# Router logits turned by three full transposes at the end of a turn, the router moved ahead of the last four groups of q/k transposes, and its exponential ahead of the second copy of q

## The chip, the cores and the metric

The kernel runs on one core of one Trainium2 chip. The metric is the device time of one execution in microseconds (us), as the median of several runs.

## The reference, cut to what matters

An image model of one block over a batch of 32. An image of 3 x 224 x 224 is cut into 196 patches of 16 x 16, each embedded into 192 numbers; with a class token and 128 text tokens this makes 325 tokens of width 192. What follows is causal attention with 12 heads of 16 (queries and keys normalised and rotated), and then one shared and three routed experts of inner width 384:

```python
h = h + attention(layernorm(h))
x = layernorm(h)
p = sigmoid(x @ router_w + routing_bias)           # 3 experts
scores, indices = top_k(p, 2); scores = scores / scores.sum()
combine_w = (one_hot(indices, 3) * scores[..., None]).sum(-2)
h = h + expert(x, shared) + sum over e of combine_w[e] * expert(x, routed[e])
# expert(x, g, u, d) = silu(x @ g) * (x @ u) @ d
```

## The kernel before, in words

All data are float32; where precision is needed a factor is split into a high part and the rest, and two or three products are added. The 325 tokens are held as three row tiles (128, 128 and 70 rows, one column is spare) or, transposed, as 326 columns.

The work is a software pipeline over the batch. One pass of the loop is a **turn** (the function `turn` of each engine). In turn i the kernel runs the feed-forward part F of image i-1 (b3), the attention A of image i (b2), the load, norm and q/k/v L of image i+1 (b1), and embeds N patch tiles for later images (N is 2 in turns 2 to 13, which are a loop over pairs of tiles, and 1 in turn 1 and turns 14 to 28; it is 0 afterwards). The router of image i runs at the end of turn i and is used in turn i+1. Every engine has its own order of work, written out by hand, and they meet only through counting semaphores: `x.at(b, n)` is the count that x has when the nth signal of image b has come.

**TensorE, end of a turn** (lines 726 to 742): the norm's transposes of image b2 (`norm2_turn`), two of the three sums `down(3, t)`, the first two groups of q/k transposes of image b1 (`first_groups`, n = 0 and 1), `down(3, 2)`, groups n = 2 and 3 (`qk_turn`), then `router(b2)`, then groups n = 4 and 5. A group is three transposes; even groups hold q, odd ones k. The PSUM banks of the groups are KEEP_BANK = [6, 7, 2, 3, 6, 7], so groups 4 and 5 wait until groups 0 and 1 have been copied out.

**TensorE, begin of the next turn** (lines 677 to 683): twelve units k = 0 to 11, each a gate and an up product of one expert's chunk (`unit`, 18 matmuls, upper and lower half of the array side by side), and behind each unit one step of attention scores (`score`). Unit 0 writes banks 2 and 3 and waits for the copies of q/k groups 2 and 3; unit 1 writes banks 4 and 5 and waits for all sums of the image before (`summed`). Between unit 0 and score 0 stands `route_turn`: it waits for the exponential of the router's logits and for the last copy of k, and turns the 4 x 326 values into token rows by three products of a 64 x 128 block with 64 x 4 columns of the identity, each of which runs as two matmuls, six in all, into bank 7. Score 0 writes banks 0 and 1 (the router's logits are in bank 0), waits for `route_exp`, and for the 48 counts of `qk_doubled[0]`: q and k of the first pair of heads, written a second time to other partitions by three DMAs (one for q, 16 counts, two for k). Unit 2 waits for `route_seen`, since it writes bank 7.

**ScalarE** (lines 896 to 911): at the end of a turn the high parts of the norm's three blocks (`keep_high`, `xt2_hi`), then three copies of q out of PSUM, each for a group of two pairs of heads (`qt_kept`). After the first of them it issues the DMAs that double q of pairs 0 and 1 on its own DMA queue (line 907). Then comes the exponential (line 910), and with the next turn the first tanh (line 827).

**VectorE** (lines 1303 to 1310): `low_part`, sum 5, the low parts of the norm (`norm2_low`, three times, `xt2_lo`), and then the three copies of k (`keep_k`, line 1178, `kt_kept`). With the next turn (lines 1241 to 1256): sums 6 and 7 of the image before (line 1075, three instructions), `gate` and `up` of unit 0, and then `route_sum` (line 1208: it reads the turned logits, adds 1, and signals `route_seen`) and the picks.

**SyncE** (lines 381 to 400) issues DMAs in order: the copy of the residual, the four loads of the next image's rows (`load_hidden`, lines 355 to 358), then for each of the three groups, behind the copies of k and q, the doublings (`double_group`); for group 0 only those of k, lines 368 and 369. Then come the stores.

**GpSimd** masks the probabilities and computes the norms' roots; the change does not touch it.

Of the kernel before, what the change touches and what calls it, by code (L numbers as in the profile page):

```python
# [28 lines left out]
P = 128  # L29
# [40 lines left out]
KEEP_BANK = [6, 7, 2, 3, 6, 7]  # L70
XT_BANK, YT_BANK, EMBED_BANK, ROUTER_BANK, ROUTE_BANK, PROJ_BANK = 6, 4, 2, 0, 7, 0
SPLIT_PARTS = len(SPLIT_AT) - 1
# [23 lines left out]
def build(nc, kept_rows, xp, x_first, txt, w_tok, bias, w_a, w_b, w_ffn, w_route, w_down, b_router, rot_cos, rot_sin,  # L96
          mask, identity, out):
    with ExitStack() as ctx:
# [218 lines left out]
        def _(sp):  # L317
# [63 lines left out]
            def turn(i, at, N, D, T, L, A, F):  # L381
# [7 lines left out]
                if T:  # L389
                    load_hidden(b0, at)  # L390
                if L:
                    for g in range(GROUPS):
                        double_group(g, b1, g > 0)
# [30 lines left out]
        def _(pe):  # L424
# [46 lines left out]
            def unit(k, b, at, D, A):  # L471
# [11 lines left out]
                elif k == 1:  # L483
                    if later(b):
                        pe.wait_ge(summed.sem, summed.at(b - 1, SUMS))
                elif k == 2:
                    if A:
                        pe.wait_ge(qt_kept.sem, qt_kept.at(b + 1, GROUPS))
                    pe.wait_ge(route_seen.sem, route_seen.at(b, 1))
                else:  # L490
                    pe.wait_ge(h_ready.sem, h_ready.at(b, k - 2))
# [7 lines left out]
            def score(n, b, F):  # L499

                p = n // 2
                if n:
                    pe.wait_ge(exp_done.sem, exp_done.at(b, n))
                elif F:
                    pe.wait_ge(route_exp.sem, route_exp.at(b - 1, 1))
                if n % 2 == 0:
                    pe.wait_ge(qk_doubled[p].sem, qk_doubled[p].at(b, 48))
                score_products(n, 0)
# [143 lines left out]

            def route_turn(b, A):

                pe.wait_ge(route_exp.sem, route_exp.at(b, 1))
                if A:
                    pe.wait_ge(kt_kept.sem, kt_kept.at(b + 1, GROUPS))
                for t in range(TILES):
                    last = mm(ps[:, ROUTE_BANK, t * P:t * P + R_COLS], route_e[0:H, t * P:(t + 1) * P], ident[0:H, 0:R_COLS],
                              True, True)  # L660
                last.then_inc(route_turned.sem, 1)
# [13 lines left out]
            def turn(i, at, N, D, T, L, A, F):  # L675
                b0, b1, b2, b3 = i + 2, i + 1, i, i - 1
                for k in range(UNITS):
                    if F:
                        unit(k, b3, at, D, A)
                        if k == 0:  # L680
                            route_turn(b3, A)
                    if A:
# [43 lines left out]
                if L:  # L726
# [5 lines left out]
                    down(3, 2, b3)  # L732
                    for n in range(2, 4):
                        qk_turn(n, b1, at, N)
                if not L:
# [4 lines left out]
                if L:  # L740
                    for n in range(4, 2 * GROUPS):
                        qk_turn(n, b1, at, N)

            def start_qk_turn(n, b):
# [58 lines left out]
            for n in range(4, 2 * GROUPS):  # L803
                start_qk_turn(n, 1)
            router(0)
            pe.wait_ge(s_ffn_high, SPLIT_PARTS)
            pe.wait_ge(s_ffn_split, SPLIT_PARTS)
# [3 lines left out]
        def _(act):  # L811
# [18 lines left out]
            def exp(n, b, bank=0):  # L830
# [5 lines left out]
                else:  # L836
                    dst, src = probs[:, p:p + 2, P_MID:P_COLS], ps[:, bank:bank + 2, 0:COLS1]
                nc.scalar.activation(dst, src, ACT.Exp, scale=ATTN_SCALE / ROOT_GAIN ** 2).then_inc(exp_done.sem, 1)  # L838

            def keep_high(h, dst, bank, turned, b, done):  # L840
# [4 lines left out]
            def turn(i, at, N, D, T, L, A, F):  # L845
# [53 lines left out]
                if L:  # L899
                    for g in range(GROUPS):  # L900
                        act.wait_ge(qk_turned.sem, qk_turned.at(b1, 2 * g + 1))
                        twice = shaped(ps[:], [[0, 2], [1, COLS]], KEEP_BANK[2 * g] * 512)
                        copy(qt[:, 2 * g:2 * g + 2, :], twice).then_inc(qt_kept.sem, 1)
                        if g == 0:
                            act.wait_ge(qt_kept.sem, qt_kept.at(b1, 1))
                            for m in range(2):
                                act.dma_start(f32(qt[1 - m:P:2, m, :]), f32(qt[m:P:2, m, :])).then_inc(qk_doubled[m].sem, 16)
                if A:
                    act.wait_ge(router_done.sem, router_done.at(b2, 1))
                    nc.scalar.activation(route_e[0:R_COLS, 0:COLS], ps[0:R_COLS, ROUTER_BANK, 0:COLS], ACT.Exp, scale=-1.0,  # L910
                                         bias=router_bias[:, 0:1]).then_inc(route_exp.sem, 1)

# [76 lines left out]
            for j in range(BLOCKS):  # L989
                keep_high(j, xt2[:, j, 0, :], N2_BANK[j], n2_turned, 0, xt2_hi)  # L990
            start_keep_q(1, 1)
            start_keep_q(2, 1)
            act.wait_ge(router_done.sem, router_done.at(0, 1))
            act.wait_ge(s_halve, 1)
            nc.scalar.activation(route_e[0:R_COLS, 0:COLS], ps[0:R_COLS, ROUTER_BANK, 0:COLS], ACT.Exp, scale=-1.0,
                                 bias=router_bias[:, 0:1]).then_inc(route_exp.sem, 1)
            turns(act, turn)
# [48 lines left out]
        def _(dve):  # L1046
# [193 lines left out]
            def turn(i, at, N, D, T, L, A, F):  # L1240
                b0, b1, b2, b3 = i + 2, i + 1, i, i - 1
                if F and later(b3):
                    if D:
                        sum_up(6, b3 - 1)
                    sum_up(7, b3 - 1)
                for k in range(UNITS):
                    if F:
                        gate(k, b3)
                        up(k, b3)
                        if k == 0:  # L1250
                            route_sum(b3)
                            for n in range(3):
# [219 lines left out]
```

## Time and profile before

| what | value |
|---|---|
| median of 3 runs | 1612.2 us (1610.06 to 1612.52) |
| the profiled execution's own time | 1611.11 us |
| its span, first to last instruction | 1609.1 us |
| TensorE busy | 1577.0 us, 98% of the span |
| VectorE busy | 1204.8 us, 75% |
| ScalarE busy | 882.5 us, 55% |
| GpSimd busy | 410.4 us, 26% |
| mean granted TensorE clock | 0.995 |

All durations come from the one profiled execution; its time is 2.0 us above its span and 1.1 us below the median. PE is TensorE's matmuls, PEld its weight loads, DVE is VectorE, ACT ScalarE, SP SyncE; a q behind a name is the engine's queue of DMA issues. A timeline row gives start and duration in us from the span's start, engine, line, operation, tiles written and read, shapes and how many instructions the row holds; in brackets the idle time ahead of it and what ended it. Line 426 is the helper of every matmul, 429 that of float32 transposes, 626 that of the q/k transposes, and 813 that of ScalarE's copies, so groups are told apart by their tiles. Ends of matmuls are modelled, so starts are the better mark.

### The profile page before, as it was taken

What the parts mean: (1) busy time and instruction counts of PE and PEld (TensorE: products, weight loads), DVE (VectorE), ACT (ScalarE), POOL (GpSimd) and SP (SyncE); (2) the same over time, 40 slices, a digit from 0 to 9 for tenths busy, and PEclk for the clock granted to TensorE, in tenths of its full rate; (3) what the DMA queues carried; (4) which work ended last, traced back from release to release, by engine and by line L of the source; (5) the groups of instructions that cost most, each with busy time, mean ns of one, the idle gap of its engine ahead of it and who ended that gap; (6) DMA issues with size and microseconds to landing.
All of it is one profiled execution on the core that took longest, in us unless ns stands there. A gap on an engine that the chain in (4) does not pass through costs nothing.

```text
span 1609.1 us, 46516 instructions
## 1 busy us (share of the span) xinstructions
PE 1577.0 (98%) x16632; PEld 1487.4 (92%) x16632; DVE 1204.8 (75%) x3383; ACT 882.5 (55%) x1896; POOL 410.4 (26%) x647
## 2 busy tenths in 40 slices
PE   6899999999999999999999999999999999999999
PEld 6699999999999999999999999999999999998998
DVE  6777787777877777877778877778877778877765
ACT  4555554556645565555566555566555566555552
POOL 1332321232311323212233212323212323212320
PEclk8999999999999999999999999999999999999999
DMA  6211221111211112111111111111111111111110
GB/s 218 74 39 59 69 69 36 48 61 62 69 48 45 54 61 69 55 44 43 49 53 57 47 42 39 50 50 57 51 39 39 48 50 57 53 38 33 36 33 13
DMA packets 75381, 86.80 MB, mean 54 GB/s; under 512 B 12720, under 2 KB 64328, under 8 KB 75208
## 3 DMA queue, kind: packets, MB, share of 16 engines
q1 hardware_dynamic: 64776, 65.45, 11.9%
q10 hardware_dynamic: 10560, 20.74, 3.9%
q8 instruction: 29, 0.48, 0.1%
q14 instruction: 16, 0.13, 0.0%
HBM read 32.44 MB, written 12.51 MB: 28 GB/s over the span
## 4 chain that ended last, share of the span: by engine, by line
PE 81%; DVE 11%; DMA 3%; issue 2%; ACT 1%; SPq 1%; POOL 0%; DVEq 0%; POOLq 0%
PE ps L426 74%; PE ps L429 5%; DMA kt<-kt 3%; DVE rotated L1166 2%; DVE xt L1106 1%; DVE o L1075 1%; PE ps L626 1%; DVE stats L1095 1%; DVE qk_split L1171 1%; DVE rotated L1138 1%; DVE kt L1178 1%; DVE h L1199 1%; SPq L368 0%; DVE rms L1150 0%; DVE mean_var L1100 0%
## 5 line engine op out<-in xcount | busy, mean ns | idle before, releaser
L426 PE MATMUL ps<-xt,wf 64*128 64x326 f32 x6912 | 598.0, 316 | 0.0
L426 PEld LDWEIGHTS ps<-xt,wf 64*128 64x128 f32 x6912 | 536.9, 186 | 3.4 <-issue 0.8
L426 PE MATMUL ps<-w_down_s,ht 128*128 128x192 f32 (+1 forms) x2304 | 413.8, 329 | 0.0
L426 PEld LDWEIGHTS ps<-w_down_s,ht 128*128 128x128 f32 (+1 forms) x2304 | 351.0, 174 | 14.5 <-issue 0.2
L1052 DVE SCALAR_TENSOR_TENSOR gated<-tanh_g,ps 128x326 f32<-128x326 f32 x384 | 188.7, 491 | 117.6 <-ACT tanh_g L827 116.4
L820 ACT ACTIVATE rows<-h,rstd 128x192 f32<-128x192 f32 (+2 forms) x279 | 151.1, 564 | 211.4 <-POOL rstd L1022 206.6
L838 ACT ACTIVATE probs<-ps 128x792 f32<-128x792 f32 (+1 forms) x384 | 254.3, 663 | 22.6 <-PE ps L426 22.5
L1011 POOL TENSOR_TENSOR probs<-probs,causal 128x512 f32<-128x512 f32 x192 | 228.9, 1192 | 132.0 <-ACT probs L838 132.0
L827 ACT ACTIVATE tanh_g<-ps 128x326 f32<-128x326 f32 x384 | 170.2, 443 | 157.7 <-PE ps L426 156.2
L1005 POOL TENSOR_TENSOR probs<-probs,causal 69x140 f32<-69x140 f32 x192 | 89.2, 465 | 480.0 <-ACT probs L838 479.9
L1058 DVE TENSOR_TENSOR ht<-gated,ps 128x326 f32<-128x326 f32 x384 | 190.1, 495 | 13.2
L1106 DVE TENSOR_TENSOR xt<-ps,xt 128x326 fp32r<-128x326 f32 x224 | 98.8, 487 | 94.7 <-ACT xt L813 94.7
L426 PE MATMUL ps<-wa_hi,xt 128*128 128x288 f32 (+3 forms) x576 | 163.0, 302 | 2.6 <-DVE xt L1106 2.6
L1016 POOL TENSOR_TENSOR rstd<-mean_var,power 128x3 f32<-128x3 f32 x64 | 12.6, 197 | 533.1 <-DVE mean_var L1100 533.1
L426 PE MATMUL ps<-qt,kt 64*128 64x326 f32 (+2 forms) x1152 | 139.7, 261 | 5.7 <-DMA kt<-kt 5.5
L813 ACT ACTIVATE rotated<-ps 128x384 f32<-128x384 f32 x96 | 47.2, 491 | 160.5 <-PE ps L426 160.5
L426 PE MATMUL ps<-wb,xt 128*128 128x288 f32 (+3 forms) x576 | 119.2, 289 | 0.0
L426 PEld LDWEIGHTS ps<-qt,kt 64*128 64x128 f32 (+1 forms) x1152 | 104.1, 168 | 10.0 <-DMA kt<-kt 6.1
L1075 DVE SCALAR_TENSOR_TENSOR o<-ps,route,o 128x192 f32<-128x192 f32 (+1 forms) x288 | 104.5, 408 | 11.0 <-PE ps L426 10.1
L426 PE MATMUL ps<-probs,v_ones 128*32 128x198 f32 (+2 forms) x2304 | 109.9, 333 | 1.3
L426 PEld LDWEIGHTS ps<-probs,v_ones 128*32 128x32 f32 (+1 forms) x2304 | 68.3, 110 | 42.0 <-issue 5.9
L426 PEld LDWEIGHTS ps<-wa_hi,xt 128*128 128x128 f32 (+1 forms) x576 | 101.5, 176 | 3.8 <-issue 1.4
(105 smaller groups left out, 2012.2 us busy)
## 6 DMA issues: line engine op xcount, KB each, us to landing
kt<-kt SPq DMA_DIRECT2D x384, 40.8 KB, 1.8
x_s<-in_xp ACTq DMA_DIRECT2D x40, 384.0 KB, 3.2
qt<-qt SPq DMA_DIRECT2D x132, 81.5 KB, 1.9
residual<-h SPq DMA_DIRECT2D x31, 288.0 KB, 2.4
out<-o SPq DMA_DIRECT2D x32, 192.0 KB
qt<-qt ACTq DMA_DIRECT2D x60, 81.5 KB, 2.8
kept_rows<-embed_rows SPq DMA_DIRECT2D x44, 96.0 KB, 1.7
h<-kept_rows SPq DMA_DIRECT2D x30, 95.2 KB
```

The costliest lines, as they stand in the source:

```text
L426: return nc.tensor.matmul(dst, lhs, rhs, start=first, stop=last)
L429: return nc.tensor.transpose(dst, src, ident[0:n, 0:n])
L813: return nc.scalar.activation(dst, src, ACT.Copy)
L820: return nc.scalar.activation(dst, src, ACT.Identity, bias=coef[:, 3, t:t + 1], scale=coef[:, 0, t:t + 1])
L827: nc.scalar.activation(tanh_g[:, k % 2, :], ps[:, GATE[k % 3], 0:COLS], ACT.Tanh, scale=0.5).then_inc(tanh_done.sem, 1)
L838: nc.scalar.activation(dst, src, ACT.Exp, scale=ATTN_SCALE / ROOT_GAIN ** 2).then_inc(exp_done.sem, 1)
L1005: nc.gpsimd.tensor_tensor(d, d, shaped(causal[0:REAL2], [[0, 2], [1, COLS2]]), ALU.mult).then_inc(masked.sem, 1)
L1011: nc.gpsimd.tensor_tensor(d, d, shaped(causal[:], [[0, 2], [0, 2], [1, P]]), ALU.mult).then_inc(masked.sem, 1)
L1052: v.scalar_tensor_tensor(out=gated[:, k % 2, :], in0=tanh_g[:, k % 2, :], scalar=1.0, in1=ps[:, GATE[k % 3], 0:COLS], op0=ALU.add, op1=ALU ...
L1058: v.tensor_tensor(ht[:, k, :], gated[:, k % 2, :], ps[:, UP[k % 3], 0:COLS], ALU.mult).then_inc(h_ready.sem, 1)
L1075: last = v.scalar_tensor_tensor(out=o[0:c, t, :], in0=d, scalar=route[0:c, 6, t, e - 1:e], in1=o[0:c, t, :], op0=ALU.mult, op1=ALU.add)
L1106: v.tensor_tensor(dst, ps[:, bank, 0:COLS], f32(hi), ALU.subtract).then_inc(low.sem, 1)
```

## The change: what it does, and its diff

On TensorE, `router(b2)` now stands directly behind `down(3, 2)`, ahead of q/k groups 2 to 5. `route_turn` leaves the place between unit 0 and score 0 and stands at the end of the turn, behind group 5; it is now three transposes of a 128 x 128 block each, and writes bank 1 in place of bank 7. Score 0 waits for `route_seen` (VectorE has read bank 1) in place of `route_exp`, and unit 2 for the last copy of k in place of `route_seen`. On ScalarE the exponential stands between the first and the second copy of q, and the DMAs that double q of pairs 0 and 1 are gone from it. SyncE issues these two, behind `load_hidden` and a wait for the first copy of q, ahead of the first doubling of k. On VectorE `route_sum` stands ahead of `gate` of unit 0. The same is done once at the start, for image 0.

```diff
-XT_BANK, YT_BANK, EMBED_BANK, ROUTER_BANK, ROUTE_BANK, PROJ_BANK = 6, 4, 2, 0, 7, 0
+XT_BANK, YT_BANK, EMBED_BANK, ROUTER_BANK, ROUTE_BANK, PROJ_BANK = 6, 4, 2, 0, 1, 0
...
                 if L:
+                    sp.wait_ge(qt_kept.sem, qt_kept.at(b1, 1))
+                    for m in range(2):
+                        double_q(m)
                     for g in range(GROUPS):
                         double_group(g, b1, g > 0)
...
                 elif k == 2:
                     if A:
                         pe.wait_ge(qt_kept.sem, qt_kept.at(b + 1, GROUPS))
-                    pe.wait_ge(route_seen.sem, route_seen.at(b, 1))
+                        pe.wait_ge(kt_kept.sem, kt_kept.at(b + 1, GROUPS))
...
                 elif F:
-                    pe.wait_ge(route_exp.sem, route_exp.at(b - 1, 1))
+                    pe.wait_ge(route_seen.sem, route_seen.at(b - 1, 1))
...
-            def route_turn(b, A):
+            def route_turn(b):
 
                 pe.wait_ge(route_exp.sem, route_exp.at(b, 1))
-                if A:
-                    pe.wait_ge(kt_kept.sem, kt_kept.at(b + 1, GROUPS))
                 for t in range(TILES):
-                    last = mm(ps[:, ROUTE_BANK, t * P:t * P + R_COLS], route_e[0:H, t * P:(t + 1) * P], ident[0:H, 0:R_COLS],
-                              True, True)
+                    last = turned(ps[:, ROUTE_BANK, t * P:(t + 1) * P], route_e[:, t * P:(t + 1) * P], P)
                 last.then_inc(route_turned.sem, 1)
...
                     if F:
                         unit(k, b3, at, D, A)
-                        if k == 0:
-                            route_turn(b3, A)
                     if A:
                         score(k, b2, F)
...
                     down(3, 2, b3)
-                    for n in range(2, 4):
-                        qk_turn(n, b1, at, N)
...
                 if A:
                     router(b2)
                 if L:
-                    for n in range(4, 2 * GROUPS):
+                    for n in range(2, 2 * GROUPS):
                         qk_turn(n, b1, at, N)
+                if A:
+                    route_turn(b2)
...
                     for g in range(GROUPS):
+                        if g == 1 and A:
+                            route_up(b2)
                         act.wait_ge(qk_turned.sem, qk_turned.at(b1, 2 * g + 1))
                         twice = shaped(ps[:], [[0, 2], [1, COLS]], KEEP_BANK[2 * g] * 512)
                         copy(qt[:, 2 * g:2 * g + 2, :], twice).then_inc(qt_kept.sem, 1)
-                        if g == 0:
-                            act.wait_ge(qt_kept.sem, qt_kept.at(b1, 1))
-                            for m in range(2):
-                                act.dma_start(f32(qt[1 - m:P:2, m, :]), f32(qt[m:P:2, m, :])).then_inc(qk_doubled[m].sem, 16)
-                if A:
-                    act.wait_ge(router_done.sem, router_done.at(b2, 1))
-                    nc.scalar.activation(route_e[0:R_COLS, 0:COLS], ps[0:R_COLS, ROUTER_BANK, 0:COLS], ACT.Exp, scale=-1.0,
-                                         bias=router_bias[:, 0:1]).then_inc(route_exp.sem, 1)
+                elif A:
+                    route_up(b2)
...
+                if F:
+                    route_sum(b3)
                 for k in range(UNITS):
                     if F:
                         gate(k, b3)
                         up(k, b3)
                         if k == 0:
-                            route_sum(b3)
                             for n in range(3):
                                 route_pick(n, b3)
```

`route_up(b)` is the wait for `router_done` and the exponential of line 910, unchanged.

## Rows read from the trace of the kernel before

**Rows 1.** The page, busy time of the engines

```profile
PE 1577.0 (98%) x16632; PEld 1487.4 (92%) x16632; DVE 1204.8 (75%) x3383; ACT 882.5 (55%) x1896; POOL 410.4 (26%) x647
```

**Rows 2.** Waits of PE, 120 to 1590 us: us in total, times, longest

```profile
PE ps L426 <- DMA kt<-kt: 5.5, 16, 0.8
```

**Rows 3.** Timeline of PE, end of turn 12 and begin of turn 13 (two embedded tiles)

```profile
666.26 0.74 PE L626 MATMUL ps<-ident_r,qk_split 128*128 128x128 f32 x6
666.83 1.07 PE L426 MATMUL ps<-xt,wr 128*4 128x326 f32 x6
667.74 0.59 PE L626 MATMUL ps<-ident_r,qk_split 128*128 128x128 f32 x6
668.26 1.63 PE L426 MATMUL ps<-xt,wf 64*128 64x326 f32 x18
669.73 0.50 PE L426 MATMUL ps<-ident,route_e 64*128 64x4 f32 x4
...
670.27 0.39 PE L426 MATMUL ps<-xt,wf 64*128 64x326 f32 x1
```

**Rows 4.** Timeline of DVE, the same stretch

```profile
665.12 1.29 DVE L1106 TENSOR_TENSOR xt<-ps,xt 128x326 fp32r<-128x326 f32 x3
666.34 1.57 DVE L1178 CAST kt<-ps 128x652 fp32r<-128x652 f32 x2
668.37 0.84 DVE L1178 CAST kt<-ps 128x652 fp32r<-128x652 f32 x1 [0.47 <-PE ps L626]
669.13 1.05 DVE L1075 SCALAR_TENSOR_TENSOR o<-ps,route,o 128x192 f32<-128x192 f32 x3
670.41 0.49 DVE L1052 SCALAR_TENSOR_TENSOR gated<-tanh_g,ps 128x326 f32<-128x326 f32 x1 [0.23 <-ACT tanh_g L827]
...
671.35 0.16 DVE L1208 TENSOR_SCALAR route<-ps 128x9 f32<-128x9 f32 x1
```

**Rows 5.** Timeline of ACT, the same stretch

```profile
666.23 1.12 ACTq L907 DMA_DIRECT2D qt<-qt  x2
667.47 1.37 ACT L813 ACTIVATE qt<-ps 128x652 fp32r<-128x652 f32 x2 [1.26 <-PE ps L626]
668.73 0.51 ACT L910 ACTIVATE route_e<-ps,router_bias 4x326 f32<-4x326 f32 x1
```

**Rows 6.** Timeline of PE, the last turn, where the router waits for DVE

```profile
1576.14 1.05 PE L426 MATMUL ps<-xt,wr 128*4 128x326 f32 x6 [0.86 <-DVE xt L1106]
```

**Rows 7.** Timeline of DVE, the last turn

```profile
1574.69 1.30 DVE L1106 TENSOR_TENSOR xt<-ps,xt 128x326 fp32r<-128x326 f32 x3 [2.73 <-ACT xt L813]
```

**Rows 8.** Timeline of PE, a boundary with one embedded tile

```profile
1101.35 1.07 PE L426 MATMUL ps<-xt,wr 128*4 128x326 f32 x6
...
1104.24 0.72 PE L426 MATMUL ps<-ident,route_e 64*128 64x4 f32 x6
1105.20 0.45 PE L426 MATMUL ps<-qt,kt 64*128 64x326 f32 x4 [0.24 <-DMA kt<-kt]
1105.49 1.00 PE L426 MATMUL ps<-xt,wf 64*128 64x326 f32 x10
```

**Rows 9.** Timeline of DVE, the same boundary

```profile
1099.75 1.29 DVE L1106 TENSOR_TENSOR xt<-ps,xt 128x326 fp32r<-128x326 f32 x3
```

**Rows 10.** Chain that ended last, the same boundary: start, us, what

```profile
1102.32 2.84 DMA kt<-kt
```

**Rows 11.** PE: nine float32 transposes of the attention output

```profile
1127.59 1.15 PE L429 MATMUL ps<-ident,y_cols 128*128 128x128 f32 x9
```

**Rows 12.** Timeline of PE: first value products of turn 13

```profile
687.62 0.76 PE L426 MATMUL ps<-probs,v_ones 128*32 128x326 f32 x8
```

**Rows 13.** The same after the boundary of rows 8

```profile
1122.54 0.76 PE L426 MATMUL ps<-probs,v_ones 128*32 128x326 f32 x8
```

**Rows 14.** DMA packets by queue, 1103.25 to 1103.80: packets, MB, share

```profile
q1 hardware_dynamic: 59, 0.05, 28.1%
```

**Rows 15.** The same, 1103.80 to 1104.35

```profile
q10 hardware_dynamic: 10, 0.01, 5.9%
```

More of the change, by code:

```diff
@@ L805, in _ @@
             router(0)
+            route_turn(0)
             pe.wait_ge(s_ffn_high, SPLIT_PARTS)
@@ L838, in exp, with route_up @@
                 nc.scalar.activation(dst, src, ACT.Exp, scale=ATTN_SCALE / ROOT_GAIN ** 2).then_inc(exp_done.sem, 1)
+            def route_up(b):
+                act.wait_ge(router_done.sem, router_done.at(b, 1))
+                nc.scalar.activation(route_e[0:R_COLS, 0:COLS], ps[0:R_COLS, ROUTER_BANK, 0:COLS], ACT.Exp, scale=-1.0,
+                                     bias=router_bias[:, 0:1]).then_inc(route_exp.sem, 1)
             def keep_high(h, dst, bank, turned, b, done):
@@ L992, in _ @@
             start_keep_q(2, 1)
-            act.wait_ge(router_done.sem, router_done.at(0, 1))
             act.wait_ge(s_halve, 1)
-            nc.scalar.activation(route_e[0:R_COLS, 0:COLS], ps[0:R_COLS, ROUTER_BANK, 0:COLS], ACT.Exp, scale=-1.0,
-                                 bias=router_bias[:, 0:1]).then_inc(route_exp.sem, 1)
+            route_up(0)
             turns(act, turn)
```

## The prediction

> **What bounds the kernel now.** I read the page first, then PE's waits, then the timelines of the engines at the seam between two turns, where all edits lie. PE is busy for 98% of the span [rows 1], so what lengthens its path lengthens the kernel. Between 120 and 1590 us only one wait of PE recurs, 16 times, on the doublings of k [rows 2]. One seam after a turn with two embedded tiles (there are 12 such) is in rows 3 to 5, one with a single tile in rows 8 to 10 (18 of this kind, after turns 1 and 14 to 30). The reader is to see that DVE arrives almost together with PE. It ends the norm's low parts at 665.12 + 1.29 = 666.41, copies k three times until 669.21, and does three sums until 670.18; unit 1, which waits for these sums, starts at 670.27 [rows 3, 4]. DVE's one idle piece there is 0.47 us, waiting for the last group of k transposes. So DVE has half a microsecond to give between 666.4 and 670.2, and no more.
>
> **Router first.** It needs all low parts of the norm, ready at 666.41. In the last turn, where nothing covers this, the low parts end at 1574.69 + 1.30 = 1575.99 and the router starts at 1576.14, 0.15 us later [rows 6, 7]. So it now starts at 666.56. The groups n = 2 and 3, which started at 666.26 [rows 3], filled this time. PE idles for 0.30 us. Behind the router (0.91 us from its start to the next group, 666.83 to 667.74) group 2 starts at 667.47 and group 3 is in PSUM 0.59 us later, at 668.06 [rows 3].
>
> **DVE's copies of k.** The first is unchanged (666.34 to 667.18). The second followed at once; now it waits until 668.10 (the third copy started 0.04 us after its transposes' end, 668.33 to 668.37). A copy alone takes 0.84, one that follows 0.73 more (two in 1.57) [rows 4]: they end at 668.94 and 669.67, where the last ended at 669.21. The old 0.47 us of idle time is used up, and 0.46 is new. The sums end 0.97 after the copies, as before (669.21 to 670.18): 670.64.
>
> **route_sum ahead of gate.** It takes 0.16 us, of which a predecessor's end covers 0.08 (it began at 671.35, `up` ended at 671.43): 670.72 [rows 4]. PE saw the sums' end 0.09 us later (670.18 to 670.27), so score 0, which now waits for `route_seen`, starts at 670.81. Queued behind this wait are score 0 and all units. Score 0 needs 0.29 us to the next unit (1105.20 to 1105.49) [rows 8]: unit 1 starts at 671.10 instead of 670.27.
>
> **PE's own part and ACT.** Six route products went between unit 0 and score 0; with score 0, partly side by side, they took 669.73 to 670.27, against 0.29 for the score alone: 0.25 us less. Three float32 transposes come in at the end, 1.15 / 9 each, 0.38 us together [rows 11]. Twelve q/k transposes in 1.1 us (0.52 to 0.57 for six) bring PE to about 668.55, the three to 668.9. Unit 0 then waits for the second copy of k, 668.94 + 0.09 = 669.03, and takes 1.47 (668.26 to 669.73), to 670.50: covered by the wait until 670.81. The exponential now runs at 666.56 + 1.07 = 667.63 to 668.14, and pushes the second copy of q (about 0.7 us, two in 1.37) to 668.85 and the third to 669.55 [rows 5]. The third was never urgent: it ended at 668.84, and SP gets to its doublings several DMAs later. The second ends just under the copy of k; if it took 0.2 us more, unit 0 would move by 0.1, still covered. The two issues of 1.12 us that leave ACT lay in its idle time (1.26 us, ended by PE) and give nothing.
>
> **SP and the DMAs.** The last issue of `load_hidden` lies well before, so SP issues the two doublings of q from 666.23 to 667.35, as ACT did [rows 5]. Those of k, due at 667.18 with the first copy of k, slip by 0.2 us. At the single-tile seam the second doubling of k, issued at 1102.32, landed 2.84 us later, at 1105.16, and released score 0 at 1105.20 [rows 8, 10]. There low parts end at 1101.04 [rows 9], the router starts at 1101.19, and by the same steps (670.81 - 666.56 = 4.25) `route_seen` releases score 0 at 1105.44, which covers the landing with 0.28 us to spare. Nor does the two-tile seam suffer: 667.39 + 0.51 + 2.84 = 670.74 at worst.
>
> Of 1103.25 to 1103.80 SP's queue has all 59 packets; ACT's queue comes back only after that, with 10 [rows 14, 15]. So what was left of ACT's doublings stood behind SP's packets already, and I take it that the order in the DMA engines stays: loads, q, k. The Trainium skill ("DMA: Bandwidth & Descriptors", section "Queues, rings and completion order") has a rule that speaks against the move: each DMA engine goes round-robin between the queues' rings, packet by packet. By that rule q on ACT's queue passes the loads, and on SP's queue it stands in front of k; that is rival (c), and it would make the sum about 5 us larger.
>
> **The sum.** From unit 1 to the first value product the single-tile seam takes 1122.54 - 1105.49 = 17.05 us [rows 8, 13]. Turn 13 takes 687.62 - 670.27 = 17.35 [rows 3, 12]: it started unit 1 with the halves of the array out of step, and gave 0.30 back. From the new start, in step, it is 671.10 + 17.05 = 688.15, 0.53 later than 687.62. At the single-tile seam unit 1 goes from 1105.49 to 1101.19 + 4.54 = 1105.73: 0.24. What follows in a turn waits on PE's own progress and is shifted with it. So 12 x 0.53 + 18 x 0.24 = 6.4 + 4.3. In the last turn no q/k transposes hide the exponential: PE waits 0.51 and transposes 0.38, less the products' 0.5: 0.4. Of the start I take nothing: score waits for other things there. Sum: +11.1 us. The profiled execution took 1611.11, 1.1 us under the median of 1612.2; I put the sum on the median: 1623.3 us.
>
> Bounds for what no row shows: the gaps of signals (0.04 to 0.15) may each be off by 0.1, and there are three in the chain, so 0.2 a seam on 30 seams, 6 us either way. At the low end score 0 follows unit 0 directly, unit 1 at 670.79 and +0.22 in two-tile turns, and landings bind the rest: +3 us.
>
> **Rivals.**
> (a) *The tail of DVE is not late, only PE's own order counts:* score 0 follows unit 0 (the low end above), 1612.2 + 3 = 1615. It needs route_seen at 670.4 or earlier, 0.3 us before my chain; against it, every link of that chain is a measured row. 0.10.
> (b) *Faster:* the middle copy of k stays hidden, unit 0 starts when PE is ready (668.9 at the latest, or 668.75 with quicker transposes), score 0 at 670.22 to 670.37, and in the single-tile turns k lands before PE asks. Unit 1 then comes at 670.5 to 670.65, no loss after 17.05 us against 687.62, and in the 18 other turns at about 1105.15, 0.35 less each: 6 us, 1606. For it: the 16 waits are on landings, and the products leave the path. It decides at DVE's sums: they would have to end by 670.1 although a copy in front of them starts 0.9 us later. 0.08.
> (c) *The doublings land late:* on one queue q's packets stand ahead of k where they did not before. The 10 packets of ACT's queue take up to 0.55 us [rows 15]; I price it at 0.5: the landing moves from 1105.16 to 1105.66, score 0 from 1105.44 to 1105.70, 0.26 more in 18 turns, 4.7 us: 1628. It decides from a landing 0.28 us later on. 0.12.
> (d) *DVE falls behind in the units:* `gate` of unit 0 follows unit 0, now 0.77 later (it started 2.15 after the unit [rows 3, 4]); unit 3 and later ones wait for `up` of two units before. PE is later as well, so the distance stays; if it shrinks by 0.2, 30 x 0.2 = 6 us more: 1629. 0.08.
>
> **How the numbers follow.** A measurement here can tell about 0.2% (3.2 us) from no change. The forecast has 0.62, its own range 1617 to 1629. Faster by over 0.2%: (b), 0.08. Within 0.2% (up to 1615.4): most of (a), 0.08. Slower: the rest, 0.84. The range leaves out (b) and the ends of (c) and (d): 1614 to 1631.
>
> **What would show it.** Right, step by step: a gap in PE of 0.3 us ahead of the router, ended by the low parts (L1106); the middle copy of k (L1178) with idle time ahead of it, ended by PE's transposes, and none before the last; the three sums ending about 0.45 us later against the router's old place; score 0 released by route_sum instead of a DMA; the list of waits led by DVE on PE's side with some 20 us over the run, and the granted clock still at 1.00. Wrong: score 0 still released by the doublings (then (c)), or unit 0 starting right behind the transposes with score 0 behind it without a wait (then (a) or (b)), or a wait for `up` ahead of units 5 to 7 (then (d)).

## The result, and the profile after

The changed kernel takes **1624.8 us** (median of 4 runs, 1623.9 to 1626.0), the kernel before, run beside it, 1611.1 (4 runs, 1606.9 to 1612.5): a ratio of 1.0088, interval 1.0069 to 1.0107. The forecast was 1623.3 us, range 1614 to 1631, slower. The profiled execution took 1623.88 with a span of 1621.9; before it was 1611.11 with 1609.1, so the span grew by 12.8 us.

The page after, busy time of the engines:

```profile
PE 1583.4 (98%) x16536; PEld 1474.0 (91%) x16536; DVE 1197.2 (74%) x3383; ACT 878.1 (54%) x1896; POOL 410.3 (25%) x647
```

No engine's sum shows where 12.8 us went: PE is busy 6.4 us longer, and its share is what it was [rows 1]. The waits of PE, 120 to 1600 us, show that the recurring wait has changed hands (before it was the doublings, 16 times, 5.5 us [rows 2]):

```profile
PE ps L429 <- DVE kt L1177: 5.2, 26, 0.2
...
PE ps L429 <- DMA kt<-kt: 0.2, 1, 0.2
PE ps L429 <- DVE route L1207: 0.2, 1, 0.2
```

The seam after turn 12, the one of rows 3 to 5. PE:

```profile
674.58 1.05 PE L429 MATMUL ps<-xt,wr 128*4 128x326 f32 x6
675.47 1.11 PE L629 MATMUL ps<-ident_r,qk_split 128*128 128x128 f32 x12
676.41 0.55 PE L432 MATMUL ps<-ident,route_e 128*128 128x128 f32 x3
677.15 1.62 PE L429 MATMUL ps<-xt,wf 64*128 64x326 f32 x18 [0.19 <-DVE kt L1177]
678.86 0.45 PE L429 MATMUL ps<-qt,kt 64*128 64x326 f32 x4
679.14 0.70 PE L429 MATMUL ps<-xt,wf 64*128 64x326 f32 x6
```

DVE:

```profile
673.14 1.29 DVE L1105 TENSOR_TENSOR xt<-ps,xt 128x326 fp32r<-128x326 f32 x3
674.35 0.83 DVE L1177 CAST kt<-ps 128x652 fp32r<-128x652 f32 x1
676.10 1.58 DVE L1177 CAST kt<-ps 128x652 fp32r<-128x652 f32 x2 [0.93 <-PE ps L629]
677.60 1.05 DVE L1074 SCALAR_TENSOR_TENSOR o<-ps,route,o 128x192 f32<-128x192 f32 x3
678.57 0.15 DVE L1207 TENSOR_SCALAR route<-ps 128x9 f32<-128x9 f32 x1
```

ACT:

```profile
675.67 0.53 ACT L842 ACTIVATE route_e<-ps,router_bias 4x326 f32<-4x326 f32 x1 [1.45 <-PE ps L429]
676.10 1.28 ACT L812 ACTIVATE qt<-ps 128x652 fp32r<-128x652 f32 x2
```

The reader is to see the chain: router at 674.58; DVE's idle 0.93 us, ended by PE's transposes; two copies of k, three sums and route_sum back to back until 678.57 + 0.15 = 678.72; score 0 at 678.86, 0.14 later. PE shows no wait ahead of score 0 here, because unit 0 starts late and its last matmuls end close to it (677.15 + 1.62 = 678.77); experiment 4 settles which of the two held it. As the ends of matmuls are modelled, they hide waits. The weight loads of the same seam (PEld) show three, ahead of the router, of unit 0 and of score 0:

```profile
674.55 0.70 PEld L429 LDWEIGHTS ps<-xt,wr 128*4 128x4 f32 x6 [0.31 <-issue]
677.12 1.39 PEld L429 LDWEIGHTS ps<-xt,wf 64*128 64x128 f32 x18 [0.40 <-ACT qt L812]
678.85 0.26 PEld L429 LDWEIGHTS ps<-qt,kt 64*128 64x128 f32 x4 [0.35 <-issue]
```

Counted from the router's start (before, with its new start put at 666.56, by the prediction's steps):

| | forecast | two-tile | single-tile |
|---|---|---|---|
| second copy of k ends | 2.38 | 2.36 | |
| unit 0 | 2.47 | 2.57 | 2.58 |
| sums end | 4.08 | 4.07 | |
| score 0 | 4.25 | 4.28 | 4.29 |
| unit 1 | 4.54 | 4.56 | 4.58 |
| first value product | 21.59 | 21.61 | 21.63 |

The two-tile column is from the rows above (unit 1: 679.14 - 674.58), the other from a single-tile seam:

```profile
1111.64 1.07 PE L429 MATMUL ps<-xt,wr 128*4 128x326 f32 x6
...
1115.93 0.45 PE L429 MATMUL ps<-qt,kt 64*128 64x326 f32 x4
1116.22 1.00 PE L429 MATMUL ps<-xt,wf 64*128 64x326 f32 x10
```

and the last row from the first value products of turn 13, 696.19 - 674.58:

```profile
696.19 0.74 PE L429 MATMUL ps<-probs,v_ones 128*32 128x326 f32 x6
```

Where the span went, from router to router in both traces: the router of turn 0 starts at 74.82, was 74.11 (+0.7); the first turn 50.31 against 48.75 (+1.6); turn 1 +0.2; the 12 two-tile turns 598.01 against 591.54 (+6.5); the other 17 turns 815.29 against 811.93 (+3.4); from the last router to the end +0.5. Together 12.8. (These are the stretches from one router to the next; the 12 are those that begin with a two-tile seam.)

### The profile page after: what moved, and what is told of

It is laid out like the page before. It is cut to its first block, busy times and chain, and to the rows that moved or that the text cites. A ratio compares the mean times of both kernels' runs of the same rounds, so it can differ in the third digit from the quotient of the medians.

```text
span 1621.9 us, 46320 instructions
## 1 busy us (share of the span) xinstructions
PE 1583.4 (98%) x16536; PEld 1474.0 (91%) x16536; DVE 1197.2 (74%) x3383; ACT 878.1 (54%) x1896; POOL 410.3 (25%) x647
## 4 chain that ended last, share of the span: by engine, by line
PE 92%; DVE 4%; issue 1%; ACT 1%; DMA 1%; POOL 0%; SPq 0%; DVEq 0%; ACTq 0%; POOLq 0%
PE ps L429 83%; PE ps L432 6%; PE ps L629 2%; DVE o L1074 1%; DMA kt<-kt 1%; DVE kt L1177 1%; DVE xt L1105 0%; DVE rotated L1165 0%; DVE qk_split L1170 0%; DVE stats L1094 0%; DMA probs<-in_x_first 0%; ACT wf L812 0%; DVE rotated L1137 0%; DVE h L1198 0%; POOL rstd L1017 0%
## 5 line engine op out<-in xcount | busy, mean ns | idle before, releaser
L429 PEld LDWEIGHTS ps<-xt,wf 64*128 64x128 f32 x6912 | 525.2, 187 | 13.6 <-ACT qt L812 11.0
L429 PE MATMUL ps<-qt,kt 64*128 64x326 f32 (+2 forms) x1152 | 122.4, 259 | 2.7 <-DMA kt<-kt 0.2
L1074 DVE SCALAR_TENSOR_TENSOR o<-ps,route,o 128x192 f32<-128x192 f32 (+1 forms) x288 | 104.5, 409 | 11.0 <-PE ps L429 10.2
L429 PEld LDWEIGHTS ps<-qt,kt 64*128 64x128 f32 (+1 forms) x1152 | 92.9, 169 | 13.4 <-issue 7.3
```

The source lines that it names most:

```text
L429: return nc.tensor.matmul(dst, lhs, rhs, start=first, stop=last)
L1074: last = v.scalar_tensor_tensor(out=o[0:c, t, :], in0=d, scalar=route[0:c, 6, t, e - 1:e], in1=o[0:c, t, :], op0=ALU.mult, op1=ALU.add)
```

## The experiments

Ten kernels ran, each timed beside the kernel before on its chip.

**1. The doublings of q on SP's queue alone** (e1_q_on_sp), in the kernel before:

```
# SP, ahead of k's doublings
+ sp.wait_ge(qt_kept.sem, qt_kept.at(b1, 1))
+ for m in range(2): double_q(m)
# ACT, behind the first copy of q
- for m in range(2): act.dma_start(... qt ...)
```

> The kernel before with one part of the change alone: the doublings of q for pairs 0 and 1 leave ACT's queue and stand on SP's, ahead of those of k. Theory (the loss comes from DVE's tail behind the early router, the order in the DMA engines stays loads, q, k): landing of the second doubling of k unchanged in single-tile turns, 0.2 us later at most in two-tile turns; time within 2 us of before. Rival (q on SP's queue now stands in front of k and lands the doublings 0.5 us later): score 0 0.5 us later in 16 or more single-tile seams, +8 us or more, since nothing covers the landing there.

Measured: 1612.9 us (10 runs) against 1612.3 (28 runs), ratio 1.0002 (0.999 to 1.0015). The second doubling of k landed 3.7 to 4.0 us behind the router in 14 of the 17 single-tile seams with loads, as before; once it came at 3.5, and twice late, at 4.7 and 5.6 (the kernel before has one such, at 4.4). So rival (c) is rejected in this kernel, and nothing of the 13 us comes from the queue. One thing was not as I had read it. The second copy of q in ACT's timeline, at the seam with its router at 666.76:

```profile
666.71 0.72 ACT L816 ACTIVATE qt<-ps 128x652 fp32r<-128x652 f32 x1 [0.57 <-PE ps L629]
```

It starts 0.05 us ahead of the router; before it started 0.64 behind it (667.47 against 666.83 [rows 3, 5]). ACT's own two DMA issues had held it, although the row named PE. It gains no time, since nobody waits for it there.

**2. Full transposes alone** (e2_transposes), in the place of the route products of the kernel before:

```
- last = mm(ps[:, ROUTE_BANK, t*P:t*P+R_COLS], route_e[0:H, ...], ident[0:H, 0:R_COLS], True, True)
+ last = turned(ps[:, ROUTE_BANK, t*P:(t+1)*P], route_e[:, t*P:(t+1)*P], P)
```

> The kernel before with one part alone: the three route products (six matmuls of 64 x 128 by 4 columns) become three full 128 x 128 transposes, in their old place between unit 0 and score 0 and in the old bank 7. Theory: they cost 0.38 us in place of some 0.5, and the halves of the array stay in step; two-tile seams gain 0 to 0.2 us each, the others wait for the doublings as before; time 0 to 3 us below before. Rival (full transposes are dearer than the small products, and the change lost by them): +0.3 us a seam, +9 us.

Measured: 1610.8, ratio 0.9991 (0.9979 to 1.0002), the same time. Unit 1 starts 3.75 us behind the router of a two-tile seam, not 3.44, and yet the first value product comes at 20.79 in both, and the 12 turns take 591.62 against 591.54. So a unit 1 that starts with the halves of the array out of step at 3.44 is worth what one in step is worth at 3.76: the 0.3 us of the prediction's sum. A unit 1 is to be compared by that, not by its start alone.

**3. The changed kernel with the router behind groups 2 and 3 again** (e3_after_router_late), and the exponential behind the second copy of q:

```
- if A: router(b2)
- if L: for n in range(2, 2*GROUPS): qk_turn(n, b1, at, N)
+ if L: for n in range(2, 4): qk_turn(n, b1, at, N)
+ if A: router(b2)
+ if L: for n in range(4, 2*GROUPS): qk_turn(n, b1, at, N)
# ACT:  if g == 1 and A  ->  if g == 2 and A
```

> The changed kernel with one part undone: q/k groups 2 and 3 stand ahead of the router again, and the exponential behind the second copy of q; route transposes stay at the end of the turn, score 0 still waits for route_seen. Theory: the wait ahead of the router goes, DVE's second copy of k follows the first at once, DVE's three sums end 3.35 us after the router's start as before, and PE is held by its own order: exponential until 1.9, groups 4 and 5 and three transposes until about 2.35, unit 0 until 3.8, unit 1 at about 4.1 after the router's start. That is 0.2 us a seam less than the changed kernel (4.56 - 0.27 = 4.29 in two-tile turns, 4.41 in single-tile ones against the same mark), -5 us, so some 8 us above before. Rival (the early router costs nothing, score 0's wait for route_seen is what counts): same time as the changed kernel.

Measured: 1621.2 (7 runs), ratio 1.0049 (1.0034 to 1.0064): about 4 us under the changed kernel. In the trace the 12 two-tile turns have 0.6 us less than there, the 17 others 2.0, and the span is 2.7 us shorter. So with the router back in its place only a small part of the 12.8 us returns, where 5 were expected, although the tail of DVE is early again (`route_seen` at 3.43 behind the router, 4.15 in the changed kernel): now PE's own order holds score 0, with the transposes at the end of the turn and unit 0 behind them. Unit 0 was to start sooner than it does, and the reason can be read off inside this kernel. A seam inside the loop:

```profile
674.14 1.07 PE L429 MATMUL ps<-xt,wr 128*4 128x326 f32 x6
...
675.83 0.55 PE L432 MATMUL ps<-ident,route_e 128*128 128x128 f32 x3 [0.18 <-ACT route_e L845]
676.72 1.62 PE L429 MATMUL ps<-xt,wf 64*128 64x326 f32 x18 [0.35 <-DVE kt L1180]
```

and one of the last turns, which stand behind the loops:

```profile
1543.93 1.07 PE L429 MATMUL ps<-xt,wr 128*4 128x326 f32 x6
...
1545.62 0.55 PE L432 MATMUL ps<-ident,route_e 128*128 128x128 f32 x3 [0.18 <-ACT route_e L845]
1546.09 1.62 PE L429 MATMUL ps<-xt,wf 64*128 64x326 f32 x18
```

Up to the transposes both go alike. Then unit 0 starts 2.58 us behind the router in the loop and 2.16 behind it outside. The last copy of k, which the profile names, is not what holds it: outside the loop that copy ends at 1546.31 (1545.47 + 0.84 in DVE's timeline), behind the start of unit 0. PE's own work at the end of a loop's turn (registers, the branch) costs nothing while matmuls are queued in front of it; a wait for another engine just ahead of the branch takes these away, and 0.42 us lie open.

**4. route_sum ahead of sums 6 and 7** (e4_after_route_sum_first), in the changed kernel:

```
+ if F: route_sum(b3)
  if F and later(b3):
      if D: sum_up(6, b3 - 1)
      sum_up(7, b3 - 1)
- if F: route_sum(b3)
```

> The changed kernel with route_sum ahead of DVE's sums 6 and 7 of the image before, nothing else. Theory (score 0 waits for route_seen at the end of DVE's tail, 4.28 us after the router's start): route_seen comes 1 us earlier, score 0 then follows unit 0 at about 4.05, and unit 1 comes at 4.3 to 4.35 in place of 4.56: -0.2 to -0.25 us a seam, -6 to -7 us. Rival (score 0 waits for something else, such as the doublings): no gain in single-tile turns, at most -3 us.

Measured: 1617.8 (10 runs), ratio 1.0034 (1.0022 to 1.0046). PE, with its router at 670.27:

```profile
672.85 1.62 PE L429 MATMUL ps<-xt,wf 64*128 64x326 f32 x18 [0.19 <-DVE kt L1177]
674.27 0.38 PE L429 MATMUL ps<-qt,kt 64*128 64x326 f32 x4
674.49 1.62 PE L429 MATMUL ps<-xt,wf 64*128 64x326 f32 x18
```

and DVE, route_sum:

```profile
673.30 0.16 DVE L1207 TENSOR_SCALAR route<-ps 128x9 f32<-128x9 f32 x1
```

Unit 0 stands where it did (2.58), and score 0 and unit 1 come 0.28 and 0.34 us earlier, at 4.00 and 4.22, with score 0 behind unit 0 without a gap; its weight loads no longer wait either. So in the changed kernel it is route_seen, the end of DVE's tail, that holds score 0, as the prediction had it. The 12 two-tile turns take 3.7 us less than in the changed kernel and the 17 others 3.5.

**5. Experiment 3 with each loop body written twice** (e5_late_unrolled), so that every second seam has no branch:

```
- with engine.Fori(0, DOUBLE_TURNS) as j: turn(j + double, ...)
+ with engine.Fori(0, DOUBLE_TURNS // 2) as j:
+     for m in range(2): turn(2*j + (double + m), ...)
# the same for the single-tile turns
```

> The kernel of e3 (changed kernel, router behind groups 2 and 3 again) with the bodies of both turn loops written twice and half as many passes, so that every second seam has no branch. In e3 unit 0 starts 2.59 us after the router in looped turns and 2.16 in the three unlooped ones. Theory (PE's sequencer cannot run ahead of the wait for the exponential, so the loop's register and branch work lies open behind it): unit 0 at 2.16 in the seams without a branch, score 0 there at about 3.65 where the doublings have landed, -0.2 to -0.35 us in some 13 seams, -3 us against e3. Rival (unit 0 waits for a copy of q or k): unit 0 at 2.59 everywhere, no gain.

Measured: 1693.1, ratio 1.05 (1.0478 to 1.0523). The seams without a branch confirm experiment 3's reading:

```profile
176.13 1.07 PE L432 MATMUL ps<-xt,wr 128*4 128x326 f32 x6
...
178.30 1.62 PE L432 MATMUL ps<-xt,wf 64*128 64x326 f32 x18
```

Unit 0 is at 2.17, and the turn from router to router takes 49.51 us where the same turn of experiment 3 took 49.99 (most of its two-tile turns took 49.90). But the seams with a branch are lost. PE behind one of them, then the waits of PE over the whole run, then the instruction queue:

```profile
231.59 2.81 PE L432 MATMUL ps<-xt,wf 64*128 64x326 f32 x18 [3.70 <-issue]
```

```profile
PE ps L432 <- issue: 52.5, 17, 4.2
```

```profile
q8 instruction: 151, 2.47, 0.6%
```

Seventeen stalls of up to 4.2 us, 52.5 us in all, ended by nothing but PE's own issue, and five times the packets on the instruction queue (29 in the changed kernel). That the longer body no longer stays where PE fetches it from fits this; it was not tested by itself. The granted clock over the run was 0.969 against 0.994, which takes part of the rest: unit 0 behind the stall needs 2.81 us instead of 1.62.

**6. Loads of hidden rows in pieces** (e6_spread), in the kernel before. Each of the four loads (127, 69, 59 rows and the rest of the text) is cut into a multiple of 16 rows and the rest:

```
+ def spread(dst, src, n, done):
+     for a, z in ((0, n // 16 * 16), (n // 16 * 16, n)):
+         sp.dma_start(dst[a:z], src[a:z]).then_inc(done, 16)
- sp.dma_start(h0[1:P, 0, :], batch_rows[..., 0:P-1, :]).then_inc(hidden_loaded.sem, 16)
+ spread(h0[1:P, 0, :], batch_rows[..., 0:P-1, :], P - 1, hidden_loaded.sem)
# the same for the three others; signals count 64 a batch
```

> The kernel before with each of the four loads of hidden rows (127, 69, 59, 69 rows) cut into two DMAs, one with a multiple of 16 rows and one with the rest; nothing of the change. In the kernel before 16 waits of PE are on the last doubling of k, which lands about 3.9 us after the router in single-tile turns while the loads trickle on SP's queue. Theory: the loads end some 4 us earlier, the doublings land at about 2.9 as in the last turn without loads, score 0 in single-tile turns moves from 3.9 to 3.2, and 0.3 to 0.4 us a turn come back in 17 turns: -5 to -7 us against before. Rival (the landing is late for another reason, or SP gets behind with four more issues): no gain, or a loss.

Measured: 1606.9 (8 runs), ratio 0.997 (0.9957 to 0.9983). The last doubling lands 2.85 us behind the router of single-tile turns instead of 3.9, and PE's waits on it, 120 to 1590 us, fall from 16 to 2:

```profile
PE ps L432 <- DMA kt<-kt: 2.1, 2, 1.2
```

The 17 turns take 807.9 against 811.9. So the doublings did bind the kernel before, in the single-tile turns. The two waits that are left, 0.9 and 1.2 us, are late landings in two of the last three turns; the second was followed by 3.4 us at the lower granted clock (0.51 over 1533.6 to 1537.0). Without them the 17 turns would take about 804 us. SP shows the other side: four issues of text rows take 2.01 us together, where in the kernel before one alone has a median of 1.76. First SP's timeline, then the line of the kernel before (durations in ns, least, median, most):

```profile
1094.35 2.01 SPq L354 DMA_DIRECT2D h<-in_txt  x4
```

```profile
L358 SPq DMA_DIRECT2D h<-in_txt x30: 1647/1760/2477, 70.1 to 1482.3; - x30
```

**7. The same loads in the changed kernel** (e7_after_spread; the same edit).

> The changed kernel with the loads cut in two as in e6. Theory (in the changed kernel score 0 waits for route_seen, no longer for the doublings): the doublings land 1 us earlier, and score 0 stays at 4.28 after the router's start; within 2 us of the changed kernel. Rival (the doublings still decide, in the single-tile turns at least): -4 us or more against the changed kernel.

Measured: 1625.1, ratio 1.0086 (1.0066 to 1.0106). The doublings land at 3.06, and score 0 stays at 4.29: no gain. After the change, in the single-tile turns too, DVE's tail decides and not a landing, but for the one wait of 0.2 us in the list after the change.

**8. Experiments 6 and 2 together** (e8_spread_transposes), in the kernel before.

> The kernel before with the cut loads of e6 and the full route transposes in place of e2: the part of the change that was not dearer, with the wait taken away that hid it. Theory: unit 1 at 3.57 to 3.75 after the router in all seams; as e6, to 1 us better: 1604 to 1607. Rival (the skewed start with the small products is as good): same as e6.

Measured: 1605.9 (6 runs) against 1612.2, ratio 0.9958 (0.9944 to 0.9972): the fastest of all, ahead of both kernels. Unit 1 starts in step 3.75 us behind the router in all seams. The 17 turns take 804.1 us, 7.9 less than before and 3.8 less than with experiment 6 alone. Those 3.8 us are not the transposes' work: they are the two late landings in the profile of experiment 6. From the routers 14 to 28 a turn takes 47.67 to 47.71 us in both, with unit 1 at 3.46 skewed there and at 3.75 in step here. By the medians the two differ by 1.0 us, and their intervals overlap. The rival expectation, that the skewed start with the small products is as good, is what the turns show.

**9. The early router alone** (e9_early_router): in the kernel before, the router ahead of groups 2 to 5 and the exponential ahead of the second copy of q; products, doublings and route_sum stay.

```
# PE
- for n in range(2, 4): qk_turn(n, b1, at, N)
  if A: router(b2)
- for n in range(4, 2*GROUPS): qk_turn(n, b1, at, N)
+ for n in range(2, 2*GROUPS): qk_turn(n, b1, at, N)
# ACT, the exponential at g == 1 of the q copies
```

> The kernel before with one part alone: router ahead of q/k groups 2 to 5 and the exponential ahead of the second copy of q; route products small and between unit 0 and score 0 as before, doublings of q on ACT. Theory (the early router costs PE a wait for the low parts and delays DVE's second copy of k, for which unit 0 waits): unit 0 at about 2.45 to 2.5 after the router's start, unit 1 at about 4.45 to 4.5; against the old mark 4.2 in two-tile turns (effective 3.66 before) and 4.3 in the others (4.2 before): 12 x 0.5 + 18 x 0.1 to 0.15, +8 to +9 us above before, two thirds of the whole loss. Rival (the loss comes from the wait for route_seen and the transposes at the end): at most +3 us.

Measured: 1632.6 (4 runs) against 1611.8, ratio 1.0132 (1.0115 to 1.0149): **slower than the whole change**, and the expectation missed it by 12 us. The seam with its router at 376.12:

```profile
376.12 1.06 PE L426 MATMUL ps<-xt,wr 128*4 128x326 f32 x6
...
378.63 1.63 PE L426 MATMUL ps<-xt,wf 64*128 64x326 f32 x18 [0.51 <-DVE kt L1180]
...
380.62 0.39 PE L426 MATMUL ps<-xt,wf 64*128 64x326 f32 x1
```

its first value product, and PE's waits of 120 to 1600 us:

```profile
397.98 0.76 PE L426 MATMUL ps<-probs,v_ones 128*32 128x326 f32 x8
```

```profile
PE ps L426 <- DVE kt L1180: 15.2, 30, 0.5
```

Unit 1 stands at 4.50, as I had expected. But the first value product comes 21.86 behind the router, 17.36 from unit 1 and not 17.05: the halves are out of step in all 30 seams. I had compared unit 1 by its start and left out what experiment 2 had just shown. The single-tile seams lose it in full, since in the kernel before they start unit 1 in step. The 12 turns take 600.9 (+9.4) and the 17 others 819.1 (+7.2). The rest of the change (transposes in step at the end, no products between unit 0 and score 0, route_sum ahead of gate) therefore wins back 5 to 8 us (medians of 1632.6 against 1624.8 and 1625.7, spans of 1628.4 against 1621.9 and 1623.6).

**10. The changed kernel once more** (e10_after_again), for its start.

> The changed kernel once more, beside e9 on the same chip, so that the two can be compared directly and the start's share can be read in a second profile. Theory: 1.0088 of before again, and the first turn (router 0 to router 1) near 50.3 us against 48.75 in the kernel before, with 10.2 us at the lower clock level in it where before had 6.8. Rival (the start's loss was chance): the first turn below 49.5.

Measured: 1625.7 (4 runs), ratio 1.0091 (1.0074 to 1.0108); the first turn takes 49.92 us, where the first profile had 50.31 and the kernel before 48.75. The loss of the change is the same to 1 us. The first turn lies between what the two theories of the start gave. The time at the lower clock level that was expected in it, 10.2 us, began ahead of the router; behind the router it was 7.1 us in the first profile and is 6.3 here. What that means is told below, under the start.

## Why the prediction was right

**The tail of DVE.** This is the forecast's chain, and it held link by link: the second copy of k ends at 2.36 (2.38), the sums at 4.07 (4.08), score 0 at 4.28 (4.25), unit 1 at 4.56 (4.54). DVE's 0.47 us of idle time ahead of the last copy [rows 4] has become 0.93 ahead of the middle one. Experiment 4 shows that score 0 waits for the end of this tail, and experiments 3 and 9 that the early router is what makes it late (`route_seen` at 3.43 without it, the sums at 4.08 with it alone). It is not the whole loss: with `route_seen` early again in either of two ways, 1.0034 (experiment 4) and 1.0049 (experiment 3) are left.

**0.53 and 0.24 us a seam.** Measured 6.5 / 12 = 0.54 and (3.4 + 0.2) / 18 = 0.20. The comparison through the first value product, with 0.30 us for the skew, is what made these right; experiment 2 shows the 0.30 by itself, and experiment 9 what becomes of a forecast without it. The 0.20 is a mean, and in part luck: the turn behind the late landing of the kernel before lost nothing (-0.3 us), and the one behind router 30, which has no loads and so no landing to wait for, lost 0.7; twelve turns between (routers 16 to 27) lost 0.19 each.

**Unit 0 at 2.47, measured 2.57.** I had it wait for the second copy of k alone. That copy ends at 676.10 + 0.84 = 676.94, and unit 0 starts 0.21 behind it, where I had put 0.09; in experiment 3, where this copy is over long before, it starts no sooner. The missing term is the end of the loop's turn in PE's own sequence, 0.42 us when it lies open, here mostly hidden behind the wait for k: in the last turns, which have no branch, unit 0 starts at 2.51, 0.14 to 0.15 behind the copy. Of the 0.12 that were missing, 0.06 are thus the gap of the signal and 0.06 the branch. Unit 0 does not decide in the changed kernel, so the sum did not feel it; in experiment 3 it did.

**"The two issues that leave ACT give nothing."** Right in time, wrong in reason: they lay not in idle time but held the second copy of q for 0.7 us (experiment 1).

**"Some 20 us" of waits for DVE on PE's side.** This sign did not come as written. The list has 5.2 us, all for copies of k, and score 0's wait for route_sum stands in it once. The wait is real (experiment 4) but hidden by the modelled ends of the matmuls; in the seam above the weight loads show 0.35 us of it, put down to "issue", and only they show the 0.31 ahead of the router, where 0.30 was forecast. The waits of weight loads put down to "issue" come to 22.8 us over the stretch of that list, and to 6.7 in the kernel before.

**The start, taken as nothing.** This is the mis-sized term: the first turn grew by 1.6 us in the first profile and by 1.2 in the second (49.92). PE at the start, after:

```profile
74.82 1.79 PE L429 MATMUL ps<-xt,wr 128*4 128x326 f32 x6 [0.83 <-DVE xt L1105]
77.29 0.90 PE L432 MATMUL ps<-ident,route_e 128*128 128x128 f32 x3 [0.68 <-ACT route_e L842]
78.12 2.81 PE L429 MATMUL ps<-xt,wf 64*128 64x326 f32 x18
```

and before:

```profile
74.11 1.79 PE L426 MATMUL ps<-xt,wr 128*4 128x326 f32 x6 [0.83 <-DVE xt L1106]
75.83 2.54 PE L426 MATMUL ps<-xt,wf 64*128 64x326 f32 x18
```

Here the last groups of transposes already stand ahead of the router, so nothing hides the exponential: unit 0 starts 3.30 us behind the router instead of 1.72, with 0.68 of open wait and 0.83 for the transposes. Yet the growth of the turn goes with the granted clock. Here is the first turn, router 0 to router 1, before, after and in experiment 8 (window and its length, busy time of PE, PEld, DVE, ACT and POOL, then PEclk, DMA share, GB/s):

```profile
74.11:122.86 48.75, 48.71 (x507) 45.60 (x507) 36.25 (x103) 26.46 (x58) 12.72 (x20) 0.96 0.14 48
74.82:125.13 50.31, 49.48 (x499) 45.68 (x500) 35.93 (x103) 26.32 (x58) 12.69 (x20) 0.93 0.13 43
76.90:126.73 49.83, 49.79 (x504) 45.94 (x505) 36.34 (x103) 26.43 (x58) 12.70 (x20) 0.94 0.13 43
```

Length times clock is 46.8 us in all three. In these stretches the clock stands at 0.50, the lower of its two levels (1.2 GHz), for 3.8 us before and 7.1 after, and at 1.00 otherwise; 18 matmuls of unit 0 take 2.81 us at the lower level and 1.62 at the upper. A microsecond at half the clock counts for half a microsecond of such work. In all twelve traces the first turn less half of its time at the lower level is 46.7 to 46.9 us, whichever the order. So the +1.6 and +1.2 us go with time at the lower level, and in this reckoning 0.2 us at most is left for the order of work. Whether the new order brings that time is not shown: the six kernels with `route_turn` at the start's end have 6.3 to 7.2 us of it, of the six others five have 3.3 to 3.9, but experiment 8, which has the old order, has 6.2 and needs 49.8 us. The first router itself starts anywhere from 73.9 to 76.9 us in these twelve traces, and at 74.8 and 76.8 in the two profiles of the changed kernel itself, so the +0.7 there is not shown to be the change's. Without the start the span grew by 10.5 us, where the sum had 11.1.

**The last turn.** 0.4 forecast, 0.5 measured. **Rivals.** (a) fell with experiment 4: score 0 waited 0.3 us longer than for unit 0. (b) needed the sums' end by 3.5 behind the new router; it came at 4.07. (c) fell in experiments 1 and 7: the doublings keep their landing, and a landing 1 us earlier changes nothing. With it falls, for transfers of this size, what I had worked out from the Trainium skill's rule ("DMA: Bandwidth & Descriptors", section "Queues, rings and completion order"), about 5 us: the move between queues alone measured 1.0002. The rule itself, in which order a DMA engine takes packets, was not tested by that. (d) does not show: 17.05 us from unit 1 to the first value product, as before.

## What to carry to other kernels

When work is moved ahead on the bound engine, look at what the other engines do with the piece that is now later: here the router gained 0.27 us, and a middle copy that came 0.9 us later used up the 0.5 us that DVE had to spare, with a wait of the bound engine at the tail's end. Compare two orders at a point where the array is in step again, not at the first instruction behind the seam. And try the parts alone: the early router by itself cost more than the whole change (1.0132 against 1.0088), the transposes in their old place cost and gained nothing that shows, and the landing that bound the old kernel was to be had by cutting its neighbours' loads.

## What the runs showed that I had not expected

- The end of a loop's turn on PE is free only behind queued work: with a wait ahead of it, unit 0 starts 0.42 us later than in the same code without a branch (2.58 against 2.16 in experiment 3, 2.17 in experiment 5).
- A loop body of two turns instead of one stalls PE 3.5 to 4.2 us at nearly every branch back, with 151 packets on the instruction queue instead of 29: 72 us over the kernel, against experiment 3.
- Starting one half of the array 0.3 us ahead of the other is worth nothing: 3.44 skewed and 3.75 in step give the same first value product.
- DMA issues on ACT delayed ACT's next copy by 0.7 us, while the profile's row named PE.
- The first turn takes 46.7 to 46.9 us plus half of its time at the lower clock level, in all twelve traces and in either order of work.
- Loads of 127, 69 or 59 rows held back small transfers behind them by 1 us; cut at a multiple of 16 they do not.
- One late transfer cost more than its wait. In the profile of experiment 1 score 0 waited 1.98 us for k once, and the granted clock then stood at 0.50 of full speed, the lower of its two levels (1.2 GHz), from 771.0 to 774.4, where it is 1.00 ahead of it. Unit 2 took 2.66 us instead of 1.62. A wait of 1.21 us in experiment 6 was followed by as long a stretch at the lower level; one of 1.17 us in experiment 1 was not. PE there, then the window (busy time by engine, then PEclk, DMA share, GB/s):

```profile
769.73 0.45 PE L429 MATMUL ps<-qt,kt 64*128 64x326 f32 x4 [1.98 <-DMA kt<-kt]
...
771.96 2.66 PE L429 MATMUL ps<-xt,wf 64*128 64x326 f32 x18
```

```profile
771.00:774.40 3.40, 3.40 (x30) 3.40 (x28) 1.78 (x5) 0.89 (x3) 1.64 (x2) 0.50 0.27 94
```
